# Local attention in a fused transformer kernel: the inverse norms of queries and keys by Newton's iteration on VectorE instead of a square root on ScalarE

## Chip, core and metric

The kernel runs on one core of a Trainium2 chip, as one launch. The metric is the device time of the launch in microseconds (us), the median of a few executions; lower is better. The engines are written as the profile writes them: PE (TensorE matmuls), PEld (TensorE weight loads), DVE (VectorE), ACT (ScalarE), POOL (GpSimd), SP (SyncE).

## The reference, cut to what matters

The whole program is four pairs of attention and feed-forward layers over x of shape 8 x 256 x 128. The change lies in the feed-forward half of layer 0, which is itself two rounds (d = 0 and 1) of local attention and a gated unit. Its attention, with 8 heads of 64 and a window of 64 tokens:

```python
def l2norm(t):
    return t / jnp.clip(jnp.linalg.norm(t, axis=-1, keepdims=True), 1e-12)
...
q, k, v = jnp.split(shift_token(x) @ wqkv, 3, axis=-1)
q, k, v = (to_heads(q), to_heads(k), to_heads(v))
q = l2norm(q) * qs
k = l2norm(k) * ksc
q, k = rotary_xpos(q, k)
o = local_attention(q, k, v)      # keys of this window and the one before
x = x + o @ wo
```

So every token needs 16 inverse norms: one for each of 8 heads of its query, and 8 of its key.

## The kernel before, in words

`local_phase` is called twice, once for each round. It handles 8 batches b of 256 tokens, each as QT = 2 tiles t of 128 tokens; the score work is done in pairs of heads, CH = 4 pairs u for each batch. One loop over slots (`for j in a.slots`, j from -13 to 39) is written out for each engine; slot j works on pair j of the scores, on pair j - 1, j - 2 and j - 3 of the later steps, and on the preparation of later batches. A table at the top of the function says in which slot of a batch's four each step of the preparation stands, for tile 0 and tile 1: MAKE (-13, -12), ROTATE (-12, -11), MEASURE and JOIN (-10, -9), INVERT (-8), DIVIDE (-7, -6), TURN and VALUE (-3, -2), OUT (8, 11). Each engine works through its own list in order and waits at semaphores; nothing reorders it.

The steps that the change touches or that stand beside them:

- MAKE: PE projects a tile to queries and keys (L1816), ACT copies them to `raw` (L1904), and for the first two batches squares them too (L1906). From batch 2 on POOL squares (L1753).
- ROTATE: three multiplications on DVE (L1966, L1970, L1971) that write `rotating` (the names h, o and sel in turn) and `swapped` (key_mask). JOIN adds the two on POOL (L1759).
- MEASURE: DVE sums the squares of each head (L1982) into `norm`, 128 x 32 for a batch. After tile 1, ACT takes the square root of `norm` into `inv_norm` (L1922).
- INVERT, once for a batch: DVE takes the maximum with 1e-12 (L1988) and the reciprocal (L1990).
- DIVIDE: POOL multiplies the rotated heads by `inv_norm` (L1773). TURN: PE transposes them (L1827), DVE and ACT copy them out (L1997, L1914).
- Scores of pair j: PE L1784, band and row maximum on DVE (L1953, four instructions), exponentials on ACT (L1890, four), reciprocal of the row totals on DVE (L1937, at the start of slot j + 1), product on POOL (L1763, L1765), transposes on PE (L1839), copies on ACT and DVE (L1878, L1943), product with the values on PE (L1794). OUT: PE L1856 and DVE L2004.

On DVE the steps of a slot stand in this order: L1937 and L1943 for earlier pairs, the four L1953, ROTATE, MEASURE, INVERT, TURN, OUT. So INVERT of a batch stands in the same slot as three multiplications of ROTATE for tile 0 of a later batch, as long as there is one. On POOL: squares, JOIN, L1763 and L1765 of the pair before, DIVIDE. `norm`, `inv_norm` have one buffer each.

ACT needs a table load (ACT_TABLE_LOAD, placed by the compiler) when it goes from the exponential to the square root or back. `Steps` is a helper: `done` raises a semaphore on an instruction and makes the same engine wait for it, so the next instruction reads what this one wrote.

Of the kernel before, what the change touches and what calls it, by code (L numbers as in the profile page):

```python
# [8 lines left out]
I32 = mybir.dt.int32  # L9
U8 = mybir.dt.uint8  # L10
ALU = mybir.AluOpType
ACT = mybir.ActivationFunctionType
# [3 lines left out]
P = 128  # L16
# [6 lines left out]
QT = S // P  # L23
# [5 lines left out]
L0_HEADS, L0F_HEADS, L1_HEADS, L2_HEADS, L3_HEADS, L3F_HEADS = 8, 8, 16, 16, 16, 16  # L29
# [5 lines left out]
ROW = C + 2  # L35
ID, SHARE = C, C + 1
RING = 8
WARM = 4
L2_CAP = 64
CHUNKS_L3 = L3_HEADS * WIDE // P  # L40
# [77 lines left out]
class Memory:  # L118
# [81 lines left out]
    def hold_routed(self, nc, ctx, tag, experts, keep):  # L200
# [7 lines left out]
        self.staged = sb("staged", [P, keep, TILES, ROW])  # L208
        self.arrived = sb("arrived", [P, RING, ROW])
        self.tokT = sb("tokens_turned", [P, 2, P])  # L210
        self.fired = sb("fired", [P, 2, 512])
        self.hid = sb("hidden", [P, 2, 512])
        self.hidT = sb("hidden_turned", [P, 2, 512])
        self.leaving = sb("leaving", [P, RING, C])
        self.back = sb("back", [P, keep, TILES, C])
# [21 lines left out]
    def hold_local(self, nc, ctx, tag):  # L237

        def sb(name, shape, dt=F32):
            return ctx.enter_context(nc.sbuf_tensor(f"{tag}_{name}", shape, dt))  # L240

        def ps(name, shape):
            return ctx.enter_context(nc.psum_tensor(f"{tag}_{name}", shape, F32))

        self.qT = sb("qT", [P, 2, CHUNKS_L0F, S])
        self.kT = sb("kT", [P, 2, CHUNKS_L0F, S])
        self.v = sb("v", [P, 3, QT, L0F_HEADS * WIDE])
        self.prob = sb("prob", [P, 3, 2, 3 * P])
        self.probT = sb("probT", [P, 2, 2, 3 * P])
        self.oT = sb("o_turned", [P, 2, CHUNKS_L0F, S])  # L250
        self.raw = sb("raw", [P, QT, 2, L0F_HEADS * WIDE])
        self.squares = sb("squares", [P, QT, 2 * L0F_HEADS * WIDE])
        self.norm = sb("norm", [P, QT, 2 * L0F_HEADS])
        self.inv_norm = sb("inv_norm", [P, QT, 2 * L0F_HEADS])
        self.top = sb("row_top", [P, 3, 2, QT])
        self.total = sb("row_total", [P, 3, 2, QT])
        self.inverse = sb("inverse", [P, 3, 2, QT])
        self.pS = ps("pS", [P, 2, 512])
        self.pT = ps("pT", [P, 2, 512])
        self.pO = ps("pO", [P, 512])  # L260
        self.pG = ps("pG", [P, 3, 512])
# [1423 lines left out]
class Bands:  # L1685
# [3 lines left out]
    def __init__(self, ph):  # L1689
        self.count = B * CHUNKS_L0F  # L1690
        self.slots = range(-13, self.count + 8)
        self.blanked = ph.sem("blanked")
        self.made_qk, self.taken_raw = ph.sem("made_qk"), ph.sem("taken_raw")
        self.squared, self.rotated = ph.sem("squared"), ph.sem("rotated")
        self.summed, self.rooted = ph.sem("summed"), ph.sem("rooted")
        self.bounded, self.inverted = ph.sem("bounded"), ph.sem("inverted")
        self.joined, self.divided = ph.sem("joined"), ph.sem("divided")
        self.turned_qk = ph.sem("turned_qk")
        self.taken_q, self.taken_k = ph.sem("taken_q"), ph.sem("taken_k")
        self.made_v, self.taken_v = ph.sem("made_v"), ph.sem("taken_v")  # L1700
        self.scored, self.topped, self.exped = ph.sem("scored"), ph.sem("topped"), ph.sem("exped")
        self.reversed, self.normed = ph.sem("reversed"), ph.sem("normed")
        self.turned, self.first_copied, self.second_copied = (ph.sem(n) for n in ("turned", "first_copied", "second_copied"))
        self.weighed, self.weighed_out = ph.sem("weighed"), ph.sem("weighed_out")
        self.projected, self.added = ph.sem("projected"), ph.sem("added")
# [16 lines left out]
def local_phase(nc, m, name, w, y, turn_cos, turn_sin, fetch=None):  # L1722
# [3 lines left out]
    MAKE, ROTATE, MEASURE, JOIN = (-13, -12), (-12, -11), (-10, -9), (-10, -9)  # L1726
    INVERT, DIVIDE, TURN, VALUE, OUT = (-8,), (-7, -6), (-3, -2), (-3, -2), (8, 11)
    with Phase(nc, name) as ph:
        a = Bands(ph)
        fetch_sync(ph, fetch)  # L1730
        nth = lambda b, t: QT * b + t + 1
# [138 lines left out]
        @ph.block.scalar  # L1870
        def _(act):
            for j in a.slots:
                u = j - 3
                if a.is_pair(u):
                    act.wait_ge(a.turned, u + 1)
                    if u >= 2:
                        act.wait_ge(a.weighed, u - 1)
                    act.activation(probT(u, 0), m.pT[:, 0, 0:3 * P], ACT.Copy).then_inc(a.first_copied, 1)  # L1878
                u = j - 4
                if a.is_pair(u):  # L1880
                    b, c = a.where(u)
                    act.wait_ge(a.weighed, u + 1)
                    if b >= 2:
                        act.wait_ge(a.projected, QT * (b - 1))
                    act.activation(m.oT[:, b % 2, c, :], m.pO[:, 0:S], ACT.Copy).then_inc(a.weighed_out, 1)
                if a.is_pair(j):
                    for t, part in enumerate((first, second)):
                        for i in range(2):
                            act.wait_ge(a.topped, 4 * j + 2 * t + i + 1)
                            act.activation(prob(j)[:, i, part], prob(j)[:, i, part], ACT.Exp, scale=-1.0,  # L1890
                                           bias=m.top[:, j % 3, i, t:t + 1],
                                           accum_out=m.total[:, j % 3, i, t:t + 1]).then_inc(a.exped, 1)
                at = a.tile_at(j, MAKE)
                if at is not None:
                    b, t = at
                    act.wait_ge(a.made_qk, nth(b, t))
                    if b > a.START:
                        act.wait_ge(a.squared, nth(b - 1 - a.START, t))
                    if b > 0:
                        act.wait_ge(a.rotated, nth(b - 1, t))  # L1900
                    if 0 < b < a.START:
                        act.wait_ge(a.summed, nth(b - 1, t))
                    for n, bank in enumerate((bankq, bankk)):
                        last = act.activation(m.raw[:, t, n, :], bank, ACT.Copy)  # L1904
                        if b < a.START:
                            last = act.activation(m.squares[:, t, n * W:(n + 1) * W], bank, ACT.Square)  # L1906
                    last.then_inc(a.taken_raw, 1)
                at = a.tile_at(j, TURN)
                if at is not None:
                    b, t = at  # L1910
                    act.wait_ge(a.turned_qk, nth(b, t))
                    if b >= 2:
                        act.wait_ge(a.scored, CH * (b - 1))
                    act.activation(m.kT[:, b % 2, :, t * P:(t + 1) * P], bankk.rearrange("p (c n) -> p c n", n=P),  # L1914
                                   ACT.Copy).then_inc(a.taken_k, 1)
                at = a.tile_at(j, MEASURE)
                if at is not None and at[1] == 1:
                    b = at[0]
                    act.wait_ge(a.summed, nth(b, 1))
                    if b > 0:  # L1920
                        act.wait_ge(a.divided, nth(b - 1, 1))
                    act.activation(m.inv_norm[:, :, :], m.norm[:, :, :], ACT.Sqrt).then_inc(a.rooted, 1)  # L1922
                at = a.tile_at(j, VALUE)
                if at is not None:
                    b, t = at
                    act.wait_ge(a.made_v, nth(b, t))
                    if b >= 3:
                        act.wait_ge(a.weighed, CH * (b - 2))
                    act.activation(m.v[:, b % 3, t, :], bankv, ACT.Copy).then_inc(a.taken_v, 1)

        @ph.block.vector
        def _(dve):
            for j in a.slots:
# [23 lines left out]
                if turn is not None:  # L1957
                    b, t = turn
# [3 lines left out]
                    qk, out, sw = by_head(m.raw[:, t]), by_head(rotating[b % 3][:, t]), by_head(swapped[:, t])  # L1962
                    at = slice(t, 4, 2)
# [9 lines left out]
                at = a.tile_at(j, MEASURE)  # L1973
                if at is not None:
                    b, t = at
# [8 lines left out]
                at = a.tile_at(j, INVERT)  # L1984
                if at is not None:
                    b = at[0]
                    dve.wait_ge(a.rooted, b + 1)
                    dve.tensor_scalar(m.norm[:, :, :], m.inv_norm[:, :, :], 1e-12, None, ALU.max).then_inc(a.bounded, 1)  # L1988
                    dve.wait_ge(a.bounded, b + 1)
                    dve.reciprocal(m.inv_norm[:, :, :], m.norm[:, :, :]).then_inc(a.inverted, 1)  # L1990
                at = a.tile_at(j, TURN)
                if at is not None:
                    b, t = at
# [5 lines left out]
                at = a.tile_at(j, OUT)  # L1999
                if at is not None:  # L2000
                    b, t = at
# [1314 lines left out]
```

## Time and profile before

| | |
|---|---|
| median of 3 runs | 2606.37 us (2605.58 to 2609.76) |
| profiled execution | 2612.42 us, of which the span from first to last instruction is 2610.6 us |
| mean granted TensorE clock | 0.874 of full speed |
| busy over the span: PE, DVE, ACT, POOL | 2038.2, 1497.1, 1223.4, 1141.2 us |
| the two calls of `local_phase` | about 253 to 465 us and 530 to 742 us of the span |

Busy shares are means over stages with different limits, so they don't say what a change inside one stage is worth; for that the stretch itself has to be read: its engines' busy times, who waits for whom, and the instructions in order of time. The two calls run nearly alike; the rows below are of the first unless they say otherwise.

### The profile page before, as it was taken

To read this page: it belongs to the slowest core of one execution; us is meant where nothing else is said; L and a number is where in the kernel's file an instruction comes from. 1 tells how busy PE (TensorE), PEld (TensorE's weight loads), DVE (VectorE), ACT (ScalarE), POOL (GpSimd) and SP (SyncE) were. 2 spreads that over 40 slices of the span, in tenths; PEclk is the share of its full clock that TensorE was granted. 3 is DMA by queue.
4 is the path that set the end of the run, shared out by engine and by line. 5 is a ranking of instruction groups with operands and counts; after the bars stand their busy time and mean duration, and the time that the engine had idled before them with its cause. 6 is when DMAs were issued, how large, how long until landed. Compare 5 with 4: busy or idle time off the path is not lost. (4 is left out here: it accounts for less than half of the span.)

```text
span 2610.6 us, 41882 instructions
## 1 busy us (share of the span) xinstructions
PE 2038.2 (78%) x14344; PEld 1262.8 (48%) x14345; DVE 1497.1 (57%) x3562; ACT 1223.4 (47%) x2862; POOL 1141.2 (44%) x1127
## 2 busy tenths in 40 slices
PE   3793679758874788868689957499999999859847
PEld 1342357525652223346457734256666666535435
DVE  5576886468755778443465443545555555467533
ACT  1563468337742467522234322256666666424422
POOL 2332796059711333143210034256777777545222
PEclk7896799879986799888889878789999999959968
DMA  5740000020002433011210012210000000034102
GB/s 142 83 48 7 0 1 1 1 98 1 1 1 34 96 45 49 4 44 54 62 55 1 1 59 63 67 61 1 1 1 1 1 1 1 1 37 49 18 27 61
DMA packets 80028, 83.52 MB, mean 32 GB/s; under 512 B 13984, under 2 KB 75168, under 8 KB 78912
## 3 DMA queue, kind: packets, MB, share of 16 engines
q1 hardware_dynamic: 67568, 59.63, 12.0%
q0 software_dynamic: 10528, 20.44, 2.4%
q8 instruction: 121, 1.98, 0.3%
q10 hardware_dynamic: 1728, 0.79, 0.3%
q14 instruction: 83, 0.68, 0.1%
HBM read 42.20 MB, written 19.05 MB: 23 GB/s over the span
## 5 line engine op out<-in xcount | busy, mean ns | idle before, releaser
L2392 POOL TENSOR_SCALAR L3x_prob<-L3x_prob,L3x_inverse 128x512 f32<-128x512 f32 x256 | 395.6, 1563 | 173.7 <-DVE L3x_inverse L2553 173.7
L2476 ACT ACTIVATE L3x_prob<-L3x_prob,L3x_row_top 128x512 f32<-128x512 f32 x256 | 182.0, 712 | 78.8 <-DVE L3x_row_top L2528 78.8
L2528 DVE CUSTOM_DVE_ANT_0 L3x_prob<-L3x_pS,L3x_mask_now 128x512 f32<-128x512 f32 x256 | 161.7, 687 | 87.1 <-PE L3x_pS L2400 87.1
L940 DVE TENSOR_REDUCE L1x_row_top<-L1x_pS 128x2 f32<-128x1024 f32 x128 | 155.1, 1222 | 64.9 <-PE L1x_pS L755 64.1
L884 ACT ACTIVATE L1x_prob_by_key<-L1x_pX 128x512 f32<-128x512 f32 x256 | 146.1, 597 | 93.1 <-PE L1x_pX L762 89.8
L2413 PEld LDWEIGHTS L3x_pT<-const,L3x_prob 128*128 128x128 f32 x1024 | 114.5, 141 | 51.4 <-issue 48.3
L2413 PE MATMUL L3x_pT<-const,L3x_prob 128*128 128x128 f32 x1024 | 134.9, 275 | 2.2 <-ACT L3x_probT L2483 2.2
L1890 ACT ACTIVATE L0f_prob<-L0f_prob,L0f_row_top 128x128 f32<-128x128 f32 (+1 forms) x256 | 106.5, 417 | 62.9 <-DVE L0f_row_top L1953 62.8
L2400 PE MATMUL L3x_pS<-L3x_kT,L3x_qT 64*128 64x512 f32 x512 | 130.8, 630 | 0.0
L2446 PE MATMUL L3x_pO<-L3x_probT,L3x_v 128*64 128x256 f32 x1024 | 124.6, 385 | 1.7 <-ACT L3x_probT L2483 1.7
L2535 DVE COPY L3x_probT<-L3x_pT 128x512 f32<-128x512 f32 x128 | 88.4, 691 | 60.2 <-PE L3x_pT L2413 59.9
L762 PE MATMUL L1x_pX<-L1x_query_stack,L1x_key_stack 53*128 53x256 bf16 x512 | 98.7, 286 | 16.9 <-DMA L1x_key_stack<-key_mask 12.5
L755 PE MATMUL L1x_pS<-L1x_key_stack,L1x_query_stack 51*128 51x512 bf16 x256 | 99.5, 431 | 12.3 <-DMA L1x_key_stack<-key_mask 9.7
L2869 ACT ACTIVATE L3f_prob_by_key<-L3f_pX 128x512 f32<-128x512 f32 x96 | 53.8, 595 | 106.6 <-PE L3f_pX L2743 104.1
L940 DVE TENSOR_REDUCE L0x_row_top<-L0x_pS 128x2 f32<-128x1024 f32 x64 | 78.0, 1222 | 43.8 <-PE L0x_pS L755 42.8
L2446 PEld LDWEIGHTS L3x_pO<-L3x_probT,L3x_v 128*64 128x64 f32 x1024 | 68.3, 136 | 71.9 <-issue 41.7
L884 ACT ACTIVATE L0x_prob_by_key<-L0x_pX 128x512 f32<-128x512 f32 x128 | 73.2, 596 | 59.3 <-PE L0x_pX L762 58.8
L1816 PE MATMUL L0f_pG<-fw,hT 128*128 128x512 f32 x128 | 79.3, 751 | 26.6 <-ACT L0f_squares L1906 17.2
L2483 ACT ACTIVATE L3x_probT<-L3x_pT 128x512 f32<-128x512 f32 x128 | 75.6, 590 | 51.9 <-PE L3x_pT L2413 51.8
L553 PE MATMUL W_pS<-const,xn 128*128 128x128 f32 x96 | 22.0, 424 | 91.9 <-DVE xn L441 91.9
L1953 DVE CUSTOM_DVE_ANT_0 L0f_prob<-L0f_pS,fw 128x128 f32<-128x128 f32 (+1 forms) x256 | 67.3, 318 | 45.7 <-PE L0f_pS L1784 45.7
L770 PE MATMUL L1x_pO<-L1x_prob_by_key,L1x_value_ones 128*9 128x256 f32 x1024 | 84.9, 408 | 1.1 <-ACT xn L878 1.1
(559 smaller groups left out, 5317.8 us busy)
## 6 DMA issues: line engine op xcount, KB each, us to landing
L0x_key_stack<-xw SPq DMA_DIRECT2D x48, 128.0 KB
L1x_key_stack<-xw SPq DMA_DIRECT2D x96, 64.0 KB
L3f_stacks<-L3f_qk_part SPq DMA_DIRECT2D x96, 64.0 KB
fw<-in_f_L1f POOLq DMA_DIRECT2D x1, 4359.0 KB, 16.6
fw<-in_f_L3f SPq DMA_DIRECT2D x1, 4357.5 KB, 12.8
fw<-in_f_L0f POOLq DMA_DIRECT2D x1, 3890.0 KB, 15.2
fw<-in_f_L2f SPq DMA_DIRECT2D x1, 3460.0 KB, 10.8
L0x_query_stack<-xw SPq DMA_DIRECT2D x42, 64.0 KB
```

What stands on the lines that cost most here:

```text
L755: return pe.matmul(m.pS[:, j % 2, t * SK:(t + 1) * SK], m.qS[at:at + rows, b % 3, a.chunk(h), t * P:(t + 1) * P], m.kS[at:at + rows, b % 3 ...
L762: return pe.matmul(m.pX[:, c // 2, c % 2 * S:(c % 2 + 1) * S], m.kS[at:at + rows, b % 3, a.chunk(h), c * P:(c + 1) * P], m.qS[at:at + rows ...
L884: act.activation(m.prob[:, n % 8, 2 * half:2 * half + 2, :], m.pX[:, half, :].rearrange("p (c n) -> p c n", n=S), ACT.Exp).then_inc(a.expe ...
L940: dve.tensor_reduce(m.top[:, g % 3, at:at + 2], m.pS[:, j % 2, :].rearrange("p (t k) -> p t k", k=SK), AX_X, ALU.max, negate=True).then_in ...
L1890: act.activation(prob(j)[:, i, part], prob(j)[:, i, part], ACT.Exp, scale=-1.0, bias=m.top[:, j % 3, i, t:t + 1], accum_out=m.total[:, j % ...
L2392: pool.tensor_scalar(prob(u, h, t), prob(u, h, t), m.inverse[:, u % 2, h, t:t + 1], None, ALU.mult).then_inc(a.normed, 1)
L2400: last = pe.matmul(m.pS[:, 2 * t + h, :], m.qT[at:at + WIDE, u % 3, t * P:(t + 1) * P], m.kT[at:at + WIDE, u % 3, :], start=True, stop=True)
L2413: last = pe.transpose(m.pT[:, half, (c * QT + t) * P:(c * QT + t + 1) * P], prob(u, h, t)[:, at:at + P], m.k["ident"])
L2446: last = pe.matmul(m.pO[at:at + WIDE, 0:S], m.v[:, p % 5, t, at:at + WIDE], probT(p, h)[:, t, :], start=t == 0, stop=t == KT - 1)
L2476: act.activation(prob(u, h, t), prob(u, h, t), ACT.Exp, scale=-1.0, bias=m.top[:, u % 2, h, t:t + 1], accum_out=m.total[:, u % 2, h, t:t + ...
L2528: dve.tensor_tensor_reduce(prob(u, h, t), m.pS[:, 2 * t + h, :], m.mask_now[:, b % 2, :], -1.0, 3.0e38, ALU.add, ALU.min, accum_out=m.top[ ...
L2535: dve.tensor_copy(probT(u, h)[:, 2:4, :], turned_half(1)).then_inc(a.high_copied, 1)
```

## The change

The square root on ACT and its semaphore `rooted` go. INVERT on DVE now starts from the sums of squares in `norm`: it bounds them by 1e-24, makes a first guess of the inverse square root from the bits (the number's bits read as an integer, times -0.5, plus 0x5f3759df, written as an integer), and runs three rounds of Newton's iteration, g = g (1.5 - 0.5 s g g). Two small tiles, `guess` and `square`, are added. Every step but the last waits for itself through `Steps`; ahead of the last the wait for `divided` of the batch before stands, which had been ACT's.

```diff
+ROOT_GUESS, ROOT_ROUNDS = float(0x5f3759df), 3
+ROOT_STEPS = 3 * ROOT_ROUNDS + 2
...
-                at = a.tile_at(j, MEASURE)
-                if at is not None and at[1] == 1:
-                    b = at[0]
-                    act.wait_ge(a.summed, nth(b, 1))
-                    if b > 0:
-                        act.wait_ge(a.divided, nth(b - 1, 1))
-                    act.activation(m.inv_norm[:, :, :], m.norm[:, :, :], ACT.Sqrt).then_inc(a.rooted, 1)
...
                 at = a.tile_at(j, INVERT)
                 if at is not None:
                     b = at[0]
-                    dve.wait_ge(a.rooted, b + 1)
-                    dve.tensor_scalar(m.norm[:, :, :], m.inv_norm[:, :, :], 1e-12, None, ALU.max).then_inc(a.bounded, 1)
-                    dve.wait_ge(a.bounded, b + 1)
-                    dve.reciprocal(m.inv_norm[:, :, :], m.norm[:, :, :]).then_inc(a.inverted, 1)
+                    dve.wait_ge(a.summed, nth(b, 1))
+                    root = Steps(dve, a.bounded, b * ROOT_STEPS)
+                    total, guess, square = m.norm[:, :, :], m.guess[:, :, :], m.square[:, :, :]
+                    root.done(dve.tensor_scalar(total, total, 1e-24, None, ALU.max))
+                    root.done(dve.tensor_scalar(guess.bitcast(I32), total.bitcast(I32), -0.5, ROOT_GUESS, ALU.mult, ALU.add))
+                    root.done(dve.tensor_scalar(total, total, -0.5, None, ALU.mult))
+                    for n in range(ROOT_ROUNDS):
+                        root.done(dve.tensor_tensor(square, guess, guess, ALU.mult))
+                        root.done(dve.tensor_tensor(square, square, total, ALU.mult))
+                        if n < ROOT_ROUNDS - 1:
+                            root.done(dve.scalar_tensor_tensor(out=guess, in0=square, scalar=1.5, in1=guess, op0=ALU.add,
+                                                               op1=ALU.mult))
+                    if b > 0:
+                        dve.wait_ge(a.divided, nth(b - 1, 1))
+                    dve.scalar_tensor_tensor(out=m.inv_norm[:, :, :], in0=square, scalar=1.5, in1=guess, op0=ALU.add,
+                                             op1=ALU.mult).then_inc(a.inverted, 1)
```

On DVE, in a slot with INVERT in the middle of a call (batch 4, slot 8), these rows stood between ROTATE and OUT before:

```order
L1966 TENSOR_TENSOR sel<-L0f_raw,xw 128x1024
L1970 TENSOR_TENSOR key_mask<-L0f_raw,xw 128x16x32
L1971 TENSOR_TENSOR key_mask<-L0f_raw,xw 128x16x32
L1988 TENSOR_SCALAR L0f_norm<-L0f_inv_norm 128x32
L1990 RECIPROCAL L0f_inv_norm<-L0f_norm 128x32
L2004 TENSOR_TENSOR xn<-xn,L0f_pG 128x128
```

In the changed kernel, at the same place of DVE's list:

```order
L1968 TENSOR_TENSOR key_mask<-L0f_raw,xw 128x16x32
L1987 TENSOR_SCALAR L0f_norm<-L0f_norm 128x32
L1988 TENSOR_SCALAR L0f_guess<-L0f_norm 128x32
L1989 TENSOR_SCALAR L0f_norm<-L0f_norm 128x32
L1991 TENSOR_TENSOR L0f_square<-L0f_guess 128x32
L1992 TENSOR_TENSOR L0f_square<-L0f_square,L0f_norm 128x32
L1994 SCALAR_TENSOR_TENSOR L0f_guess<-L0f_square,L0f_guess 128x32
...
L1991 TENSOR_TENSOR L0f_square<-L0f_guess 128x32
L1992 TENSOR_TENSOR L0f_square<-L0f_square,L0f_norm 128x32
L1998 SCALAR_TENSOR_TENSOR L0f_inv_norm<-L0f_square,L0f_guess 128x32
L2013 TENSOR_TENSOR xn<-xn,L0f_pG 128x128
```

Two instructions have become twelve (the dots hold the second round), 16 times in the program; nothing else moves on DVE.

On ACT, from the slot before INVERT of batch 3 into the slot of INVERT, the rows were:

```order
L1904 ACTIVATE L0f_raw<-L0f_pG 128x512 x2
L1922 ACT_TABLE_LOAD
L1922 ACTIVATE L0f_inv_norm<-L0f_norm 128x32
L1878 ACTIVATE L0f_probT<-L0f_pT 128x384
L1885 ACTIVATE L0f_o_turned<-L0f_pO 128x256
L1890 ACT_TABLE_LOAD
L1890 ACTIVATE L0f_prob,L0f_row_total<-L0f_prob,L0f_row_top 128x128 x2
```

and are now:

```order
L1908 ACTIVATE L0f_raw<-L0f_pG 128x512 x2
L1882 ACTIVATE L0f_probT<-L0f_pT 128x384
L1889 ACTIVATE L0f_o_turned<-L0f_pO 128x256
L1894 ACTIVATE L0f_prob,L0f_row_total<-L0f_prob,L0f_row_top 128x128 x2
```

The square root and both table loads are gone. Over the program 16 square roots and 21 table loads go from ACT (11 ahead of a square root, 10 of the 12 ahead of an exponential); one load for the exponentials is left in each call.

## Rows read from the trace of the kernel before

**Rows 1.** Windows of the first call: engines' busy time, clock, DMA.

```profile
core 0: us, PE busy (x) PEld busy (x) DVE busy (x) ACT busy (x) POOL busy (x), PEclk, DMA share, GB/s
330.00:366.00 36.00, 29.98 (x222) 20.56 (x222) 31.35 (x92) 25.94 (x86) 36.00 (x24) 0.95 0.01 1
366.00:421.00 55.00, 44.81 (x359) 32.99 (x358) 43.10 (x131) 38.36 (x118) 44.99 (x36) 0.91 0.00 1
```

**Rows 2.** Waits between 320 and 460 us: us, times, longest.

```profile
ACT L0f_prob L1890 <- DVE L0f_row_top L1953: 27.9, 24, 4.9
POOL L0f_prob L1763 <- DVE L0f_inverse L1937: 23.7, 14, 2.7
DVE L0f_prob L1953 <- PE L0f_pS L1784: 17.9, 19, 2.5
POOL L0f_squares L1753 <- ACT L0f_raw L1904: 5.4, 2, 3.0
DVE L0f_inverse L1937 <- ACT L0f_prob L1890: 3.8, 6, 1.1
```

**Rows 3.** Tile inv_norm, whole span: ns min/median/max, first and last start.

```profile
L1922 ACT ACTIVATE L0f_inv_norm<-L0f_norm x16: 229/229/251, 270.4 to 689.4; 128x32 f32<-128x32 f32 x16
L1988 DVE TENSOR_SCALAR L0f_norm<-L0f_inv_norm x16: 167/272/1866, 272.9 to 690.6; 128x32 f32<-128x32 f32 x16
```

**Rows 4.** ACT's groups of table loads: busy us, mean ns, idle before.

```profile
L1890 ACT ACT_TABLE_LOAD x12 | 15.4, 1283 | 0.2
L1922 ACT ACT_TABLE_LOAD x11 | 14.1, 1283 | 1.0 <-POOL h L1773 0.8
```

**Rows 5.** ACT in order of time around one square root: start, duration.

```profile
366.00 1.28 ACT L1922 ACT_TABLE_LOAD   x1
367.29 0.23 ACT L1922 ACTIVATE L0f_inv_norm<-L0f_norm 128x32 f32<-128x32 f32 x1
...
369.49 0.40 ACT L1890 ACTIVATE L0f_prob<-L0f_prob,L0f_row_top 128x128 f32<-128x128 f32 x1
```

**Rows 6.** DVE in order of time, small dependent operations of a layer norm.

```profile
242.86 0.17 DVE L438 SCALAR_TENSOR_TENSOR row_offset<-row_moments,row_rstd 128x16 f32<-128x16 f32 x1
242.95 0.34 DVE L441 TENSOR_SCALAR xn<-x,row_moments,row_rstd 128x128 f32<-128x128 f32 x1
```

**Rows 7.** DVE groups by shape, other layers: two-input operations.

```profile
L2935 DVE TENSOR_TENSOR L3f_row_top<-L3f_row_top,L3f_top_earlier 128x4 f32<-128x4 f32 x32 | 5.3, 166 | 1.1
L1275 DVE TENSOR_TENSOR scores<-scores,row_sum 128x128 f32<-128x128 f32 x1 | 0.3, 291 | 0.0
```

**Rows 8.** DVE in order of time, INVERT of batch 4.

```profile
350.01 0.59 DVE L1988 TENSOR_SCALAR L0f_norm<-L0f_inv_norm 128x32 f32<-128x32 f32 x1
350.63 0.35 DVE L1990 RECIPROCAL L0f_inv_norm<-L0f_norm 128x32 f32<-128x32 f32 x1
350.90 0.23 DVE L2004 TENSOR_TENSOR xn<-xn,L0f_pG 128x128 f32<-128x128 f32 x1
351.04 0.16 DVE L1937 RECIPROCAL L0f_inverse<-L0f_row_total 128x4 f32<-128x4 f32 x1
```

**Rows 9.** POOL in order of time, the same stretch.

```profile
349.50 1.06 POOL L1763 TENSOR_TENSOR L0f_prob<-L0f_prob,L0f_inverse 128x256 f32<-128x256 f32 x1
350.52 0.82 POOL L1765 TENSOR_TENSOR L0f_prob<-L0f_prob,L0f_inverse 128x384 f32<-128x384 f32 x1
351.30 1.89 POOL L1753 TENSOR_TENSOR L0f_squares<-L0f_raw 128x1024 f32<-128x1024 f32 x1
353.15 1.59 POOL L1763 TENSOR_TENSOR L0f_prob<-L0f_prob,L0f_inverse 128x256 f32<-128x256 f32 x1
```

**Rows 10.** DVE in order of time, around INVERT of the first batch.

```profile
275.52 3.33 DVE L1966 TENSOR_TENSOR o<-L0f_raw,xw 128x1024 f32<-128x1024 f32 x1 [2.04 <-ACT L0f_squares L1906]
```

**Rows 11.** DVE in order of time, around INVERT of the last batch.

```profile
414.51 0.35 DVE L1990 RECIPROCAL L0f_inv_norm<-L0f_norm 128x32 f32<-128x32 f32 x1
418.57 0.29 DVE L2004 TENSOR_TENSOR xn<-xn,L0f_pG 128x128 f32<-128x128 f32 x1 [3.70 <-PE L0f_pG L1856]
```

More of the change, by code:

```diff
@@ L253, in hold_local @@
         self.norm = sb("norm", [P, QT, 2 * L0F_HEADS])
+        self.guess = sb("guess", [P, QT, 2 * L0F_HEADS])
+        self.square = sb("square", [P, QT, 2 * L0F_HEADS])
         self.inv_norm = sb("inv_norm", [P, QT, 2 * L0F_HEADS])
@@ L1694, in __init__ @@
         self.squared, self.rotated = ph.sem("squared"), ph.sem("rotated")
-        self.summed, self.rooted = ph.sem("summed"), ph.sem("rooted")
+        self.summed = ph.sem("summed")
         self.bounded, self.inverted = ph.sem("bounded"), ph.sem("inverted")
```

## The prediction, made before the changed kernel was run

> **What bounds the kernel now.** I looked first at the two stretches of the local attention, since nothing else changes, and there at the busy times by stage. Between 330 and 366 us POOL is busy for all of the 36.00 us and DVE for 31.35; between 366 and 421 us PE has 44.81 of 55, POOL 44.99, DVE 43.10, ACT 38.36 [rows 1]. ACT, from which the change takes work, is the least busy of the four; DVE, to which it gives work, is one of two that fill the middle of the call. Then the waits: ACT waits for DVE's row maxima for 27.9 us in 24 waits, POOL for DVE's reciprocal L1937 for 23.7 us, while DVE waits for ACT 3.8 us and POOL for ACT's copy L1904 5.4 us; DVE's own large wait is 17.9 us for PE's scores [rows 2]. So the chain runs over DVE and POOL, with pieces of PE between, and ACT mostly follows. The last view is DVE and POOL in order of time around one INVERT [rows 8, 9]. L1988, on 32 elements, took 0.59 us: it started at 350.01 and ended with POOL's L1763 (350.56). Over all 16 this instruction takes from 0.167 to 1.866 us [rows 3]. So a small DVE operation is held until the POOL operation that is under way is done.
>
> **What goes from ACT.** 21 table loads at 1.283 us [rows 4] are 26.9 us, and 16 square roots at 0.229 [rows 3] 3.7: 30.6 us of ACT's time in all, or 15 in each call. Whether any of it is on the path: the waits that it could shorten are the two of rows 2 for ACT, 3.8 + 5.4 = 9.2 us in the first call's middle. The 3.8 are in front of L1937, in six waits of at most 1.1 us, mostly in slots that have no table load; the 5.4 are POOL's, ahead of its squares, and when POOL squares earlier it only meets DVE's ROTATE, since the two can't run together. I take 0 and keep up to 9.2 for each call as the bound on the side of gain.
>
> The row gives a switch as 1.29 us from the start of the load to the start of the next ACTIVATE (366.00 to 367.29) [rows 5]. The Trainium skill (ScalarE: Activation LUTs, What ACT_TABLE_LOAD costs) puts a switch at about 2.66 us, since a drain of 1.38 comes behind the load. By the page 21 switches would be an estimated 56 us of ACT's time and not 27; the trace shows no such drain.
>
> **What comes to DVE.** Three TENSOR_SCALAR, six TENSOR_TENSOR, three SCALAR_TENSOR_TENSOR of 128x32, each waiting for the one before. A TENSOR_SCALAR of this shape takes 0.167 us when nothing holds it [rows 3]. A TENSOR_TENSOR takes 0.166 with 4 elements and 0.291 with 128 [rows 7], so about 0.194 with 32; SCALAR_TENSOR_TENSOR with 16 took 0.17 [rows 6], so the same. From the end of one to the start of a dependent one it is 0.03 us (350.60 to 350.63) [rows 8]. Three links at 0.20 and eight at 0.23 are 2.44; the last one costs 0.09, since what follows doesn't read it (242.86 to 242.95) [rows 6]. That makes 2.53 us from the start of INVERT to the next instruction of DVE. Before, with nothing in the way, it was 0.20 for L1988 and 0.27 for L1990 (350.63 to 350.90) [rows 8], 0.47 in all. **The net cost of one inversion is 2.06 us of DVE**, 33 us for 16.
>
> **What the lock adds.** Before, one operation of INVERT could be held by POOL; L1990 never was. Now POOL can slip an operation into each of the gaps between twelve. It can do so only with work that it has: while DVE is in INVERT, the next product L1763 waits for L1937, which stands behind INVERT on DVE. For batch 4 I replay it on rows 8 and 9. The first link ends at 350.60 as before; POOL takes L1765 (350.52 to 351.34), and the second link ends behind it; POOL takes L1753 (351.30 to 353.19), and the third is held until then. From 353.2 there are ten links left: one at 0.20, eight at 0.23, the last 0.09, so INVERT ends at 355.3 instead of 350.90. DVE is 4.4 us late. POOL, which took the next L1763 at 353.15, now waits for L1937 (L2004 and L1937 start within 0.14 of each other, and L1937 takes 0.16) until 355.6: POOL is 2.5 us late. Which of the two counts depends on whose work is the scarcer afterwards. POOL has no idle time from 330 to 366 [rows 1] while DVE has 4.65 us, and a DVE that is behind catches up in its waits for PE, so I take POOL's 2.5, and 4.4 as the upper bound.
>
> **The sum for one call.** Batch 0: DVE waits 2.04 us right behind INVERT [rows 10], which covers the chain on DVE, but POOL's first DIVIDE comes 2.06 later: between 0 and 2.06, I take 1. Batches 1 and 5, where POOL has nothing to slip in or is already held: 2.06 each, 4.1. Batches 2, 3, 4 and 6, where one of POOL's squares L1753 falls into INVERT as it does for batch 4 [rows 9]: 2.5 each, 10.0. Batch 7: DVE idles 3.70 us behind L1990 [rows 11], which covers 2.06 and most of a hold: 0. Together 15.1 us a call, 30 for both. Against the profiled execution of 2612.4 us that gives 2642; the median of the runs shown is 6 us lower, and by it I predict **2637 us**. With DVE's side (2.1 + 4.1 + 17.6 = 23.8 a call) it is 48 and 2654. With all of the cover used, 2.06 x 6 less the 9.2 that ACT could give back is 3 a call, 2613.
>
> The Trainium skill (SBUF — State Buffer, Who interferes with whom) says that a Vector instruction with two inputs in SBUF and a GpSimd instruction that reads SBUF lock each other out for the whole instruction. Nine of the twelve new operations are of that kind. By that rule every gap between them is a place where POOL can get in first; the trace has it for single operations only (0.59 for L1988).
>
> **The rivals.**
> - *Absorbed.* DVE has 17.9 us of waits for scores in the middle [rows 2], and one can think that it starts the next slot late but gets its scores sooner. For it: the last batch, where 3.70 us hide everything [rows 11]. Against it: these waits are for PE, and PE's work of the slot comes behind DVE's copies; in the slots with INVERT DVE has none. It would leave a third of the sum, +10: 2616.
> - *The lock at every link.* If POOL finds work for more gaps than two, or PE's clock falls more often in the longer pauses (0.91 against 0.95 where there are more of them [rows 1]), the cost goes to DVE's side or beyond: 2654 to 2670.
> - *Faster: the table loads were on the path.* Each batch from 3 on takes two loads and a root out of ACT between two slots, 2.8 us, ahead of the exponentials of the slot with INVERT (366.00 to 369.49 less two copies) [rows 5]. If the exponentials are what the slot waits for, each such batch gains up to 2.8 and pays 2.06: 10 batches by 0.7, with the covered ones at nothing, is 7 us, 2599. It decides if DVE waits for ACT in that slot; there it is in ROTATE and waits for nothing (0.0 idle ahead of L1988 [rows 8]). The skill's rule to batch activations by table set (same page, Table sets) points this way, and by its 2.66 us for a switch an estimated 5.5 us would be saved for each such batch.
> - *It doesn't do what it says.* The order of the changed program shows the loads gone, so this has no chance of its own.
>
> **How the numbers follow.** My forecast 0.5, absorbed 0.2, lock at every link 0.2, faster 0.1. The range reaches from the low bound with full cover, 2612, to 2662, in the third case: what is outside is the faster case and a part of the last. No change, within 0.2% (about 5 us, what a measurement of this kernel can tell), comes from the edge between absorbed and faster: 0.06. Faster 0.09, slower 0.85.
>
> **What would show it.** The span of the two calls longer by 10 to 24 us each; the rest of the kernel as before. ACT's groups of table loads gone but for two in L1894's line, ACT busy 31 us less and waiting for DVE longer than 27.9 in the middle. DVE busy 25 to 45 us more; the twelve operations at 0.17 to 0.20 us at the least, and a few of each INVERT at 0.6 to 1.9, held by POOL. POOL's wait for L1937 grows from 23.7 us. I am wrong if the new operations show long times in more than three places of an INVERT, if the free chain is far from 2.5 us, or if ACT's earlier copies L1904 let POOL and DVE take turns better than they do now.

## The result: 2% slower, and the profile after

The changed kernel takes 2662.52 us (2656.72 to 2667.22, four executions) against 2608.07 for the kernel before (four, same chip): ratio 1.0199, interval 1.0175 to 1.0224. That is 54 us more. I had forecast slower, by 30 us, added to a before of 2606.37; 54 on top of that is 2661, just inside the range, while 2662.52 itself is 0.5 us above its upper end. The profiled execution took 2667.22 us, with a span of 2665.4 us, 54.8 more than before.

The page after, its first part (busy us, share, instructions):

```profile
PE 2057.5 (77%) x14344; PEld 1275.8 (48%) x14345; DVE 1554.4 (58%) x3722; ACT 1197.0 (45%) x2825; POOL 1135.8 (43%) x1127
```

ACT is busy 26.4 us less (the loads and roots that went add up to 30.6; where the other 4 are isn't traced), DVE 57.3 us more. Not all of the latter is new work. These are DVE's groups of the two key multiplications of ROTATE, for both calls (busy us, mean ns of one, idle before):

```profile
L1968 DVE TENSOR_TENSOR key_mask<-L0f_raw,xw 128x512 f32<-128x512 f32 x32 | 61.1, 1909 | 0.0
L1967 DVE TENSOR_TENSOR key_mask<-L0f_raw,xw 128x512 f32<-128x512 f32 x32 | 52.4, 1638 | 0.0
```

The change doesn't touch them, and the same instructions took 1382 and 1381 ns on average before, so 25 us of the 57 are ROTATE being held longer. The new links (the twelve dependent operations of INVERT) are all at their free length but the first, as the tiles `norm` and `guess` show (ns min/median/max, first and last start), beside [rows 3]. The first was held, at 1.86 us, in three of the eight INVERTs of each call:

```profile
L1987 DVE TENSOR_SCALAR L0f_norm<-L0f_norm x16: 167/174/1867, 273.6 to 743.0; 128x32 f32<-128x32 f32 x16
L1991 DVE TENSOR_TENSOR L0f_square<-L0f_guess x48: 191/192/194, 274.2 to 745.0; 128x32 f32<-128x32 f32 x48
```

The window that answers to the first of [rows 1] (columns as there: us, busy of PE, PEld, DVE, ACT and POOL, clock, DMA), and waits between 320 and 460 us, beside [rows 2]. It covers the same microseconds and not quite the same slots: slot 4 starts at 335.34 now, and at 323.79 before.

```profile
330.00:366.00 36.00, 30.15 (x213) 19.69 (x213) 31.38 (x84) 21.68 (x74) 29.48 (x21) 0.90 0.01 1
```

```profile
ACT L0f_prob L1894 <- DVE L0f_row_top L1950: 49.1, 22, 5.6
POOL L0f_prob L1767 <- DVE L0f_inverse L1934: 28.0, 13, 3.5
```

POOL, which had no idle time from 330 to 366, now has 6.5 us of it, and DVE has no more free time than before. Busy times alone don't explain that; the order in time does. This is DVE (start, duration) around INVERT of batch 2, in slot 0, and in the slot behind it:

```profile
312.39 0.68 DVE L1968 TENSOR_TENSOR key_mask<-L0f_raw,xw 128x512 f32<-128x512 f32 x1
313.00 1.86 DVE L1987 TENSOR_SCALAR L0f_norm<-L0f_norm 128x32 f32<-128x32 f32 x1
...
317.24 0.17 DVE L1934 RECIPROCAL L0f_inverse<-L0f_row_total 128x4 f32<-128x4 f32 x1
317.33 0.26 DVE L1950 CUSTOM_DVE_ANT_0 L0f_prob<-L0f_pS,fw 128x128 f32<-128x128 f32 x1
...
318.28 1.69 DVE L1963 TENSOR_TENSOR h<-L0f_raw,xw 128x1024 f32<-128x1024 f32 x1
319.89 2.38 DVE L1967 TENSOR_TENSOR key_mask<-L0f_raw,xw 128x512 f32<-128x512 f32 x1
322.20 2.82 DVE L1968 TENSOR_TENSOR key_mask<-L0f_raw,xw 128x512 f32<-128x512 f32 x1
```

And POOL's in the same stretch (in brackets the idle time before and who ended it):

```profile
312.92 1.90 POOL L1757 TENSOR_TENSOR L0f_squares<-L0f_raw 128x1024 f32<-128x1024 f32 x1 [2.14 <-ACT L0f_raw L1908]
317.49 0.61 POOL L1767 TENSOR_TENSOR L0f_prob<-L0f_prob,L0f_inverse 128x256 f32<-128x256 f32 x1 [2.66 <-DVE L0f_inverse L1934]
318.06 0.83 POOL L1769 TENSOR_TENSOR L0f_prob<-L0f_prob,L0f_inverse 128x384 f32<-128x384 f32 x1
318.84 2.88 POOL L1777 TENSOR_TENSOR sel<-sel,L0f_inv_norm 128x1024 f32<-128x1024 f32 x1
321.69 2.78 POOL L1763 TENSOR_TENSOR h<-h,key_mask 128x1024 f32<-128x1024 f32 x1
```

The same place before, DVE and then POOL (these rows weren't among those above):

```profile
308.71 0.17 DVE L1988 TENSOR_SCALAR L0f_norm<-L0f_inv_norm 128x32 f32<-128x32 f32 x1
308.91 0.35 DVE L1990 RECIPROCAL L0f_inv_norm<-L0f_norm 128x32 f32<-128x32 f32 x1
...
310.17 1.56 DVE L1966 TENSOR_TENSOR h<-L0f_raw,xw 128x1024 f32<-128x1024 f32 x1
311.65 1.09 DVE L1970 TENSOR_TENSOR key_mask<-L0f_raw,xw 128x512 f32<-128x512 f32 x1
312.67 1.31 DVE L1971 TENSOR_TENSOR key_mask<-L0f_raw,xw 128x512 f32<-128x512 f32 x1
...
308.75 1.89 POOL L1753 TENSOR_TENSOR L0f_squares<-L0f_raw 128x1024 f32<-128x1024 f32 x1 [2.25 <-ACT L0f_raw L1904]
310.61 1.59 POOL L1763 TENSOR_TENSOR L0f_prob<-L0f_prob,L0f_inverse 128x256 f32<-128x256 f32 x1
312.16 1.27 POOL L1765 TENSOR_TENSOR L0f_prob<-L0f_prob,L0f_inverse 128x384 f32<-128x384 f32 x1
313.39 2.34 POOL L1773 TENSOR_TENSOR sel<-sel,L0f_inv_norm 128x1024 f32<-128x1024 f32 x1
```

Two meetings of DVE and POOL have changed. **The first**: before, L1988 started 0.04 us ahead of POOL's squares and was free (0.17); after, L1987 starts 0.08 us behind them and is held until they are done (1.86). **The second**, in the slot behind INVERT. Before, POOL still had its squares to finish when DVE reached the row maxima; its two short products then met ROTATE, and the long DIVIDE began only when ROTATE was nearly over. After, POOL has run dry (2.66 us of waiting for L1934), so it does its short products beside the row maxima and comes to DIVIDE and JOIN just as ROTATE begins. Then each holds the other in turn: L1963, DIVIDE, L1967, JOIN, L1968 end one after the other (319.97, 321.72, 322.27, 324.47, 325.02; ends are start plus duration).

What this costs is seen in the periods from the first row maximum of one slot to that of the next (us; worked out from the timelines, first call; batches 2 to 7 are inverted in slots 0, 4, 8, 12, 16, 20):

| slot | before | after | e1 | e3 | e4 | e6 | e9 | e10 | e11 |
|---|---|---|---|---|---|---|---|---|---|
| 0, INVERT | 5.01 | 8.84 | 6.71 | 7.48 | 8.84 | 6.71 | 6.81 | 5.01 | 5.01 |
| 4, INVERT | 7.05 | 9.08 | 6.96 | 7.73 | 9.71 | 7.03 | 5.26 | 7.06 | 5.65 |
| 8, INVERT | 7.29 | 9.28 | 7.15 | 7.93 | 10.65 | 8.53 | 8.26 | 7.29 | 5.02 |
| 12, INVERT | 7.50 | 8.54 | 6.41 | 7.19 | 9.77 | 6.64 | 5.02 | 7.22 | 5.48 |
| 16, INVERT | 5.02 | 8.54 | 6.40 | 7.19 | 9.74 | 6.41 | 7.21 | 6.41 | 5.49 |
| 1, behind | 5.36 | 8.30 | 8.30 | 8.30 | 6.60 | 6.59 | 8.30 | 5.45 | 7.86 |
| 5, behind | 5.50 | 8.31 | 8.30 | 8.31 | 6.60 | 6.61 | 6.25 | 5.50 | 7.85 |
| 9, behind | 6.01 | 8.31 | 8.31 | 8.30 | 6.62 | 6.61 | 8.30 | 6.01 | 7.85 |
| 13, behind | 8.31 | 8.30 | 8.29 | 8.30 | 6.60 | 6.62 | 5.59 | 7.09 | 7.86 |
| 17, behind | 5.60 | 8.30 | 8.30 | 8.29 | 6.62 | 6.62 | 7.08 | 8.30 | 7.85 |
| 20, last INVERT | 7.00 | 4.27 | 3.26 | 3.25 | 5.52 | 3.25 | 4.68 | 3.26 | 4.68 |

After less before, by call: five slots with INVERT 12.4 us, five slots behind 10.7, the last INVERT -2.7, other slots 0.5; the stretch from the first multiplication of ROTATE to slot 0, with batches 0 and 1, 4.8. That is 25.7 for the first call; the second, by the same reading, has 26.1. Together 51.8 of 54.8 us. Read from the first instruction of a call to its last OUT it is 25.2 and 25.6, and the other 4 us lie outside of the calls: 1.4 less between them, 5.4 more behind the second. No edit touches what lies behind the second call, and in the profiled executions of all variants it took 1854.7 to 1876.5 us, so 5.4 is nothing to explain. It also means that medians that differ by a few us say less than the calls themselves.

### The profile page after: what moved, and what is told of

It is laid out like the page before. It is cut to its first block and busy times, and to the rows that moved or that the text cites. A ratio compares the mean times of both kernels' runs of the same rounds, so it can differ in the third digit from the quotient of the medians.

```text
span 2665.4 us, 42005 instructions
## 1 busy us (share of the span) xinstructions
PE 2057.5 (77%) x14344; PEld 1275.8 (48%) x14345; DVE 1554.4 (58%) x3722; ACT 1197.0 (45%) x2825; POOL 1135.8 (43%) x1127
## 5 line engine op out<-in xcount | busy, mean ns | idle before, releaser
L888 ACT ACTIVATE L0x_prob_by_key<-L0x_pX 128x512 f32<-128x512 f32 x128 | 73.2, 596 | 57.8 <-PE L0x_pX L766 57.3
L2492 ACT ACTIVATE L3x_probT<-L3x_pT 128x512 f32<-128x512 f32 x128 | 75.6, 590 | 51.9 <-PE L3x_pT L2422 51.8
```

The costliest lines, as they stand in the source:

```text
L888: act.activation(m.prob[:, n % 8, 2 * half:2 * half + 2, :], m.pX[:, half, :].rearrange("p (c n) -> p c n", n=S), ACT.Exp).then_inc(a.expe ...
```

## The experiments

The theories, once the result was there: A, the longer chain costs all, ACT's relief nothing (my own, resized); B, the chain and ACT's relief both cost, each in part, the latter since POOL squares earlier and so sits in ROTATE of the same slot; C, what costs is the meeting of ROTATE with DIVIDE and JOIN, which either part can bring about. The kernel before had medians of 2609.21 beside e1 to e4, 2610.01 beside e5 to e8, 2608.77 beside e9 to e11 and 2610.66 beside e12.

**e1: ACT's part alone.** INVERT is again two instructions; square root and table loads stay away, so the kernel divides by the sum of squares and leaves the root out.

```diff
 dve.wait_ge(a.summed, nth(b, 1))
-root = Steps(dve, a.bounded, b * ROOT_STEPS)
...
+dve.tensor_scalar(m.norm[:, :, :], m.norm[:, :, :], 1e-24, None, ALU.max).then_inc(a.bounded, 1)
+dve.wait_ge(a.bounded, b + 1)
...
+dve.reciprocal(m.inv_norm[:, :, :], m.norm[:, :, :]).then_inc(a.inverted, 1)
```

> The changed kernel without the Newton iteration: INVERT is again two operations on DVE (maximum, then the reciprocal of the sum of squares, so the square root itself is left out), and ACT has no root and no table loads for it. Theory A (the time went into the twelve links on DVE and what they bring): this is the kernel before with 31 us less on ACT, so 2600 to 2608 us; the only gain is behind the last INVERT of each call, where the slot took 7.0 us before and 4.3 after. Theory B (ACT that is earlier lets POOL square earlier, into ROTATE of the same slot, and that costs): 2620 us or more, with L1963 to L1968 longer than before in the slots with INVERT.

2641.42 us, ratio 1.0122 (1.0100 to 1.0143): 32 us slower, with nothing but work taken from ACT. Its DVE and POOL at slot 0:

```profile
306.40 1.86 DVE L1985 TENSOR_SCALAR L0f_norm<-L0f_norm 128x32 f32<-128x32 f32 x1
308.30 0.35 DVE L1989 RECIPROCAL L0f_inv_norm<-L0f_norm 128x32 f32<-128x32 f32 x1
...
306.33 1.90 POOL L1757 TENSOR_TENSOR L0f_squares<-L0f_raw 128x1024 f32<-128x1024 f32 x1 [2.14 <-ACT L0f_raw L1908]
308.77 0.61 POOL L1767 TENSOR_TENSOR L0f_prob<-L0f_prob,L0f_inverse 128x256 f32<-128x256 f32 x1 [0.54 <-DVE L0f_inverse L1934]
```

The squares win by 0.07 us, DVE is held, POOL waits 0.54, and every slot behind INVERT takes 8.30. ACT explains the 0.07. Before, its square root stood ahead of the first exponential, and now doesn't; this is ACT before and then after:

```profile
304.42 0.23 ACT L1922 ACTIVATE L0f_inv_norm<-L0f_norm 128x32 f32<-128x32 f32 x1
304.67 1.28 ACT L1890 ACT_TABLE_LOAD   x1
305.96 0.40 ACT L1890 ACTIVATE L0f_prob<-L0f_prob,L0f_row_top 128x128 f32<-128x128 f32 x1
...
307.62 1.05 ACT L1904 ACTIVATE L0f_raw<-L0f_pG 128x512 f32<-128x512 f32 x2
```

```profile
308.83 1.28 ACT L1894 ACT_TABLE_LOAD   x1
...
311.79 1.05 ACT L1908 ACTIVATE L0f_raw<-L0f_pG 128x512 f32<-128x512 f32 x2
```

Counted from the slot's first row maximum (304.21 and 308.49), the load starts at 0.46 before and 0.34 after, the squares at 4.54 and 4.43, while DVE's L1988/L1987 stands at 4.50 and 4.51. A is wrong: it had 2600 to 2608. B, with 2620 or more, is still possible.

**e2: DVE's part alone.** The kernel before, root on ACT, with one TENSOR_SCALAR and eight TENSOR_TENSOR of 128x32 put between maximum and reciprocal, each waiting for the one before, results unused; with the maximum that makes ten ahead of the reciprocal (nine are new, not the ten of the expectation below).

```diff
+root.done(dve.tensor_scalar(guess, m.norm[:, :, :], -0.5, None, ALU.mult))
+for n in range(8):
+    root.done(dve.tensor_tensor(square, guess, m.norm[:, :, :], ALU.mult))
```

> The kernel before, root and table loads on ACT as they were, with ten more dependent operations of 128x32 ahead of the reciprocal in INVERT (one TENSOR_SCALAR, nine links in all that write nothing that is used), 2.1 us more of DVE. Theory A: all of the loss is here and none of ACT's small gain, 2662 to 2672 us. Theory B: half of it or less, 2625 to 2640.

2663.09, ratio 1.0195 (1.0167 to 1.0223): the full 54 us. The parts are 32 and 54 where the whole is 54: they don't add, since either one makes every slot behind INVERT 8.30. That speaks for C. B fails here, with 2625 to 2640; A's number for this run alone (2662 to 2672) came true, so it takes e1 beside it to drop A.

**e3: one round of Newton's iteration instead of three**, so a less exact root (`ROOT_ROUNDS` 3 to 1), six operations in INVERT.

> The changed kernel with one round of Newton's iteration instead of three (a rougher inverse norm): six operations, 1.2 us instead of 2.54. If every INVERT costs its own length and no more, 1.35 us go from 14 INVERTs: about 2643 us. If the loss is mostly that ROTATE of the slot behind meets POOL's DIVIDE and JOIN in step (8.30 us for that slot instead of 5.4 to 6.0), it depends on whether POOL still runs dry during INVERT: 2635 to 2645 if those slots stay at 8.3, 2615 to 2625 if they fall back to 5.5.

2657.3, ratio 1.0190 (1.0162 to 1.0217), span 2645.1. Slots with INVERT are 1.35 us shorter than in the changed kernel, which is about the six links at 0.23; slots behind stay at 8.30, so POOL's running dry doesn't hang on the chain's length. But the median is 5 us lower and not the 17 or more expected: the slots two behind INVERT (2, 6, 10, 14, 18) grow by 5.4 us in the first call and 3.4 in the second, against 6.8 and 6.9 saved in the slots with INVERT. The two calls together are 11.5 us shorter, for 22 us of links taken away.

**e4: the changed kernel with DIVIDE one slot later**, `DIVIDE` (-7, -6) to (-6, -5), so that only JOIN can meet that ROTATE.

> The changed kernel with DIVIDE one slot later for both tiles (-6 and -5 instead of -7 and -6), so that POOL's first DIVIDE no longer stands in the slot behind INVERT in which DVE has its second ROTATE. Theory C (the slots behind INVERT are long since ROTATE and POOL's long operations hold each other): those slots fall from 8.3 to about 6 us, some 10 us a call, 2640 us. Theory A in its narrow form (only the length of the chain): 2662, no change.

2644.53, ratio 1.0127 (1.0106 to 1.0148), 18 us better than the changed kernel's 2662.52. All slots behind are 6.60, but those with INVERT grow to as much as 10.65. In that one, slot 8, POOL is still in the DIVIDE of the slot before (to 357.15), then does both of its squares, and the second (361.75 to 364.09) holds the first link until 364.12.

**e5: the kernel before with the same DIVIDE**, and **e6: e1 with it** (root left out).

> The kernel before with DIVIDE one slot later (-6, -5). Theory C says that the kernel before is quick because in four of five batches its slot behind INVERT (5.4 to 6.0 us, once 8.31) starts while POOL still has its two short products to do, and not DIVIDE. Then moving DIVIDE away can gain only in the one slot of 8.31 and costs a little where the slots were at 5.5 and go to the 6.6 of the run before: about 2609 us, between 2600 and 2618. If late DIVIDE is simply better by itself, it gains the 18 us that it gained on the changed kernel: 2591.

> ACT's part alone (no root, no table loads, no Newton links; the square root is left out of the computation) with DIVIDE one slot later. Theory C: the 32 us that ACT's part alone cost are the collision of ROTATE with DIVIDE and JOIN, so most of them go: 2610 to 2620 us, slots behind INVERT at 6.6. Theory B in its other form (POOL's earlier squares sit in ROTATE of the slot with INVERT, and that is the loss): they stay there, 2630 to 2641.

e5: 2619.27, ratio 1.0042 (1.0025 to 1.0060), a little above its expected range; slot 20, with the last INVERT, takes 10.02 us in it. e6: 2616.72, ratio 1.0031 (1.0014 to 1.0048). So B's other form, squares that sit in ROTATE and cost 2630 or more, is out. Without DIVIDE in that slot ACT's relief costs nothing on balance (2616.72 against 2619.27), where it cost 32 us with it. The balance has two sides: slot 20 falls from 10.02 to 3.25, and the slots with INVERT and the two behind each grow by 7.1 us in the first call and 8.0 in the second; in e1 they grew by 17. By this reading the collision with DIVIDE is a little over half of what the relief costs, and slot 20 hides the rest. And what the chain costs once the collision is out is e4 less e6: 28 us, for 16 times 2.07 us, 33 in all.

**e7: INVERT one slot earlier** (-9), and **e8: that with DIVIDE late and two buffers for `inv_norm`**, to get both costs out.

> The changed kernel with INVERT one slot earlier (-9, right behind MEASURE), where DVE has no ROTATE and waits about 2 us for PE; DIVIDE stays. If the length of the chain costs by itself where it stands, the slot with ROTATE goes from 9.1 to about 6.6 and the slot before from 4.1 to about 5.2, and the slots behind stay at 8.3: 7 us a call, 2648 us. If the loss doesn't depend on where the chain stands: 2662.

> Both moves on the changed kernel: INVERT at -9, DIVIDE at -6 and -5, and two buffers of inv_norm so that the last link doesn't wait for POOL. If chain and collision are separate costs, both go: 2644 less 14, 2630 us. Against the kernel before it stays slower by the links that are not covered, unless the table loads were worth more than they seemed; then 2600.

e7: 2646.45, ratio 1.0160 (1.0128 to 1.0192). e8: 2646.59, ratio 1.0146 (1.0117 to 1.0175). e7's total came as expected (2648) by luck: the slots with ROTATE fell to 4.1 to 5.2 us, not 6.6, and those with INVERT rose to 7.1 to 10.3, not 5.2. e8 missed: the two moves don't add. Slots with INVERT (now 3, 7, 11) take 9.38, 9.06 and 10.23 in e8, where e7 has 9.43, 7.36 and 10.31. The traces show why. This is INVERT in slot 3 of e7, DVE and then POOL:

```profile
327.28 1.73 DVE L1987 TENSOR_SCALAR L0f_norm<-L0f_norm 128x32 f32<-128x32 f32 x1
329.05 0.53 DVE L1988 TENSOR_SCALAR L0f_guess<-L0f_norm 128x32 int32<-128x32 int32 x1
330.40 1.83 DVE L1991 TENSOR_TENSOR L0f_square<-L0f_guess 128x32 f32<-128x32 f32 x1
332.26 0.19 DVE L1992 TENSOR_TENSOR L0f_square<-L0f_square,L0f_norm 128x32 f32<-128x32 f32 x1
...
328.94 0.60 POOL L1767 TENSOR_TENSOR L0f_prob<-L0f_prob,L0f_inverse 128x256 f32<-128x256 f32 x1
330.30 1.88 POOL L1757 TENSOR_TENSOR L0f_squares<-L0f_raw 128x1024 f32<-128x1024 f32 x1
```

POOL has a backlog there: JOIN holds the first link, the two products the next two, squares the fourth, and the chain takes 6.67 us (327.28 to 333.95) instead of 2.54. In slot 11 of both e7 and e8 the chain takes over 7 us, with up to five links held. This is the lock at every link that the prediction had as a rival: it needs a chain that meets a POOL with work, which the changed kernel doesn't have.

**e9: one late DVE.** The kernel before with one more reciprocal of 128x32, in batch 2 alone, twice in the program, result unused.

```diff
+if b == 2:
+    dve.reciprocal(m.guess[:, :, :], m.inv_norm[:, :, :])
 dve.tensor_scalar(m.norm[:, :, :], m.inv_norm[:, :, :], 1e-12, None, ALU.max).then_inc(a.bounded, 1)
```

> The kernel before with one instruction more in each call: for batch 2 alone, a reciprocal of 128x32 (0.27 us, its output not used) ahead of L1988. In the kernel before L1988 of that batch starts 0.04 us before POOL's second squares; here it starts behind them, is held for about 1.6 us, and POOL runs dry behind the squares. Theory C: the order in which the two meet there sets whether the slots behind INVERT take 5.4 or 8.3 us, and it lasts: 2625 to 2645 us, nearly the loss of ACT's part alone. Theory A: the instruction costs its own 0.3 us and at most the hold, 2 us a call: 2610 to 2614.

2619.78 against 2608.77, ratio 1.0045 (1.0027 to 1.0063): 11 us for 2 x 0.27 us of work; more than A had (2610 to 2614) and less than C (2625 to 2645), so both missed. DVE and POOL in slot 0:

```profile
310.34 1.71 DVE L1991 TENSOR_SCALAR L0f_norm<-L0f_inv_norm 128x32 f32<-128x32 f32 x1
...
310.12 1.89 POOL L1754 TENSOR_TENSOR L0f_squares<-L0f_raw 128x1024 f32<-128x1024 f32 x1 [2.25 <-ACT L0f_raw L1905]
312.56 0.61 POOL L1764 TENSOR_TENSOR L0f_prob<-L0f_prob,L0f_inverse 128x256 f32<-128x256 f32 x1 [0.54 <-DVE L0f_inverse L1938]
```

The pattern of after appears at once (6.81, 8.30), but unlike e1 it doesn't stay: slots 5, 13 and 17 are 6.25, 5.59 and 7.08, and only slot 9 is 8.30 again. The two kernels differ in more than one instruction, since e9 still has ACT's roots and table loads. In slot 12 of e1, POOL and DVE:

```profile
380.68 2.26 POOL L1757 TENSOR_TENSOR L0f_squares<-L0f_raw 128x1024 f32<-128x1024 f32 x1 [1.77 <-ACT L0f_raw L1908]
381.12 1.86 DVE L1985 TENSOR_SCALAR L0f_norm<-L0f_norm 128x32 f32<-128x32 f32 x1
```

and in slot 12 of e9:

```profile
383.19 1.89 POOL L1754 TENSOR_TENSOR L0f_squares<-L0f_raw 128x1024 f32<-128x1024 f32 x1 [2.97 <-ACT L0f_raw L1905]
382.43 0.17 DVE L1991 TENSOR_SCALAR L0f_norm<-L0f_inv_norm 128x32 f32<-128x32 f32 x1
```

From the slot's first row maximum DVE's instruction starts at 3.57 us in both, and the squares, which wait for ACT's copy, at 3.13 in e1 and at 4.33 in e9. So without the loads the squares win this meeting by 0.44 us, and with them they lose it by 0.76.

**e10: e1 with its 0.1 us given back, once** (root left out). One ACT copy of 128x128 (0.29 us), ahead of the copy to `raw` for batch 3, tile 1.

```diff
+if (b, t) == (3, 1):
+    act.activation(m.idle[:, 0:P], m.k["ident"], ACT.Copy)
```

> ACT's part alone (2641 us; the square root is left out), with one ACT copy of 128x128 (0.3 us, its output not used) for batch 3, tile 1, ahead of the copy to raw that releases POOL's second squares beside INVERT of batch 2. Those squares then start some 0.2 us behind L1985 instead of 0.07 ahead of it. Theory C: the first slot behind INVERT falls from 8.30 to about 5.4 us, and later ones as long as POOL keeps its backlog: 2610 to 2635. Theory A or B: 2641 to 2643.

2613.10, ratio 1.0015 (0.9993 to 1.0038), 28 us better than e1:

```profile
308.19 0.17 DVE L1988 TENSOR_SCALAR L0f_norm<-L0f_norm 128x32 f32<-128x32 f32 x1
...
308.32 1.89 POOL L1758 TENSOR_TENSOR L0f_squares<-L0f_raw 128x1024 f32<-128x1024 f32 x1 [2.33 <-ACT L0f_raw L1911]
```

DVE wins by 0.13 us, is free, and slots 1 to 9 fall back to what they were before; at slot 16 the link is held again, and slot 17 takes 8.30. With e1 this is the clearest pair: one meeting a call, and what follows from it, is worth 28 us.

**e11: the kernel before with POOL's two products first in each slot**, ahead of squares and JOIN.

> The kernel before with POOL's two short products L1763 and L1765 first in every slot, ahead of the squares and JOIN. PE waited for them 10 us in the middle of a call, behind JOIN. If that is on the path and the lock plays no part: 2590 to 2600 us. If ROTATE then meets DIVIDE, JOIN or squares in each slot instead of the short products, as theory C has it, the slots behind INVERT go to 8.3 and it is slower: 2620 to 2645.

2623.61, ratio 1.0060 (1.0043 to 1.0077). Slots behind INVERT are all 7.85, slots with it 5.0 to 5.7: the products done early, POOL's second squares and DIVIDE meet ROTATE every time.

**e12: the changed kernel with e10's copy.**

> The changed kernel with the same single ACT copy of 0.3 us as in the run before, for batch 3, tile 1. If the changed kernel too lost the meeting of L1987 with POOL's squares by 0.08 us and nothing else, the slots behind INVERT fall back as they did there: 2635 us or less. If twelve links (2.54 us) outlast the squares (1.9 us) whichever of the two goes first, POOL runs dry in either case, the slots behind INVERT stay at 8.3 us, and it is 2655 to 2667 us, no change.

2665.25, ratio 1.0197 (1.0163 to 1.0230): no better than the change.

```profile
311.93 0.17 DVE L1990 TENSOR_SCALAR L0f_norm<-L0f_norm 128x32 f32<-128x32 f32 x1
312.12 1.86 DVE L1991 TENSOR_SCALAR L0f_guess<-L0f_norm 128x32 int32<-128x32 int32 x1
...
312.05 1.90 POOL L1758 TENSOR_TENSOR L0f_squares<-L0f_raw 128x1024 f32<-128x1024 f32 x1 [2.33 <-ACT L0f_raw L1911]
316.39 0.61 POOL L1768 TENSOR_TENSOR L0f_prob<-L0f_prob,L0f_inverse 128x256 f32<-128x256 f32 x1 [2.45 <-DVE L0f_inverse L1937]
```

The first link wins its meeting, the second loses it; and twelve links last longer than the squares, so POOL runs dry either way. No version was faster than the kernel before.

## Why the prediction was right in direction and too low

- **Free chain, 2.53 us: right.** In slot 4, where nothing holds it, INVERT runs from 341.34 to the next instruction at 343.88, 2.54. TENSOR_SCALAR took 0.17 to 0.18, TENSOR_TENSOR and SCALAR_TENSOR_TENSOR 0.19.
- **"I take 0" for ACT's relief: wrong, and the step with the most to learn from.** Alone it costs 32 us (e1). I reasoned that POOL, squaring earlier, would only meet ROTATE; it met the instruction behind ROTATE, by 0.1 us in slot 0 and by 0.4 in slots 12 and 16. Only the last batch gained (slot 20, 7.00 to 4.27), the gain that the faster rival expected everywhere. I had listed better turns as what would prove me wrong; they became worse.
- **What the lock adds inside INVERT: wrong mechanism here, right size by luck.** For batch 4 I replayed two POOL operations slipping in. None did: POOL waited for L1934 by then. Over all 16 INVERTs only the first link was ever held. Slots with INVERT still grew by 12.4 us a call, where I had 12.1 for batches 2 to 6, but as 3.8, 2.0, 2.0, 1.0 and 3.5, where I had 2.5, and 2.06 for batch 5. The mechanism itself exists: e7 shows it where POOL has a backlog.
- **The term that was missing: the slots behind INVERT,** 10.7 us a call and 21 in all. The sum ended where INVERT ended. I counted POOL being late by 2.5 us and never asked what POOL would start first when it resumed, and beside what. e3 shows the term apart from the chain's length, e4 to e6 that DIVIDE is its other half, e10 that it can be switched off.
- **Batches 0 and 1**: 3.1 expected, 4.8 measured. **Batch 7**: 0 expected, -2.7.
- **The rivals.** "Lock at every link" names the time that came, by a mechanism that didn't come in this kernel: POOL found less work for the gaps, not more. Absorbed is out, and so is faster.
- **The rule on the lock** (Trainium skill, SBUF — State Buffer, Who interferes with whom). The trace agrees that whoever starts first keeps the other out to its end (e1 against e10). I used it to count nine links with two inputs; the same section says that TENSOR_SCALAR can take the shared ports as well, and in the changed kernel and e12 those were the ones that were held (L1987 1.86, e12's L1991 1.86), and in e7 one with two inputs was too (L1991 1.83). How many links can be held mattered less than whether POOL had work.

**Shown**: that the meeting of ROTATE with DIVIDE and JOIN makes the 8.30 (e4, e6, e10), that either part brings it (e1, e2), and that the chain costs besides (e4 less e6), though less than link by link (e3). **Read from traces, with no run made to test it**: that the pattern keeps itself up in e1 and not in e9 because the squares come 1.2 us sooner without the loads, and that e7 and e8 lose their gain to links held one by one. **Open**: where the rest of e3's gain goes, and a full account of the slots two behind INVERT. PE's mean clock fell from 0.874 to 0.865 in the profiled executions. An execution of the changed kernel at 0.874 took 2659.17 us, against 2612.42 for the kernel before at the same mean, so the clock leaves 47 of the 55 us to explain; no run tests it further.

## What to carry to other kernels

When two engines share a lock, price a longer wait by what each engine starts when it ends, not by its length: replay one slot beyond the change. A backlog on the follower (work that it already may start) can be what keeps its long operations away from the leader's; a change that lets it run dry, or releases it a tenth of a microsecond sooner, can cost more than the work moved. The same backlog is what holds a chain link by link when the chain stands beside it (e7). Look in the trace before for one slot that already shows the bad pattern: here slot 13 took 8.31 against 5.4 to 6.0 of its like, and its period was the price to put on the others.

## What the runs showed that I had not expected

With ACT's loads gone, a start 0.07 us behind POOL's squares instead of 0.13 us ahead of them, once in a call, decides 28 us of 2640 (e1, e10); with the loads in place a like flip was worth 11 (e9). Two engines that hold each other operation by operation take the sum of their work: three multiplications, DIVIDE and JOIN, 6.7 us from 318.28 to 325.02, where the shortest of each in the trace add up to 6.8 (1.22, 0.68, 0.68, 1.90, 2.34). The slot around them took 8.29 to 8.31 us wherever the pattern arose with the first DIVIDE in it: in every slot behind INVERT of five kernels (the changed one, e1, e2, e3, e12) and in single slots of three (before, e9, e10). And a chain of small dependent operations is held at once per POOL operation that is ready: once at most in the changed kernel, where POOL soon waited for work behind the chain, and up to four times in e7 and five in e8, where it had a backlog.
